# Four table stages of a graph network: loops written out by tile, five row buffers, longer leads, and the table's rows made by ScalarE

## The diff under test

Table stages alone change, and what the next stage reads of them.

- The loops over 50 tiles are written out for every engine (`staggered`), without the hardware loop.
- ACT's body makes the table's row: it reads the product from PSUM, with the tile's scale as a per-partition operand (tab1: none). DVE's `emit` is gone. For tab3 DVE keeps the addition to x (`add3`), under a semaphore of its own, and the second half of the product goes to a bank of its own (`beside`).
- `rows` has five buffers. The turned columns of tab0 and tab1 go from PSUM to `node_cols` itself, and GpSimd's copy is gone; tab2 and tab3 have a ring of five `cols`.
- Leads: DVE change 15, measure 14, gather 13, norm 11, add 0; ACT root 9, relu 5, copy 2, emit 0; PE turn 2, body 0.
- In `aggregate`, PE reads `node_cols` as it is; the copy to `root_cols` and its semaphore are gone.

```diff
+def staggered(count, *steps):
+    most = max(lead for lead, _ in steps)
+    for at in range(-most, count):
+        for lead, f in steps:
+            if 0 <= at + lead < count:
+                f(at + lead)
...
-                            pe.wait_ge(s_taken, i + 1)
-                            pe.wait_ge(s_rooted, i + 1)
+                            if i:
+                                pe.wait_ge(s_rooted, i)
                             for c in (0, 1):
-                                pe.matmul(side[0:P, 0:D], root_cols[:, c * P:(c + 1) * P], root_w[:, c, :],
+                                pe.matmul(side[0:P, 0:D], node_cols(net, i)[:, c * P:(c + 1) * P], root_w[:, c, :],
...
-                        act.wait_ge(s_rooted, i + 1)
-                        act.activation(root_cols[:, :], node_cols(net, i), ACT.Copy).then_inc(s_taken, 1)
...
-        rows = [ph.sb(f"rows{b}", [P, D]) for b in (0, 1)]
-        cols = [ph.sb(f"cols{b}", [Q, 2 * P]) for b in (0, 1)]
+        rows = [ph.sb(f"rows{b}", [P, D]) for b in range(STORE)]
+        ring = [ph.sb(f"cols{b}", [Q, 2 * P]) for b in range(STORE if not keep else 0)]
...
-                if keep:
-                    def kept(t, b, turn):
-                        pool.wait_ge(s_copied, t + 1)
-                        pool.tensor_copy(node_cols(net, t), cols[b % 2][:, :]).then_inc(s_kept, 1)
...
+                def relu(t):
+                    if t % STORE == 0:
+                        act.wait_ge(s_norm, t // STORE + 1)
+                    if t >= STORE:
+                        act.wait_ge(s_turned, t - STORE + 1)
+                    stage(act, t, rows[t % STORE]).then_inc(s_staged, 1)
...
+                def emit(t):
+                    act.wait_ge(s_product, t + 1)
+                    if t >= RING and t % STORE == 0:
+                        act.wait_ge(s_stored[t // STORE % 2], 16 * (t // RING))
+                    if t >= RING and init:
+                        act.wait_ge(s_init, t - RING + 1)
+                    act.activation(slot(t), product[t % 2][0:P, 0:D], ACT.Copy,
+                                   scale=1.0 if scale is None else scale[:, t:t + 1]).then_inc(s_emitted, 1)
...
-                for_tiles(act, T, copy, ahead=((8, root), (2, relu)), ring=RING, turns=True)
+                staggered(T, (9, root), (5, relu), (2, copy), (0, emit))
...
                     pe.wait_ge(s_copied, t + 1)
+                    if t >= 2:
                         pe.wait_ge(s_emitted, t - 1)
+                        if after:
+                            pe.wait_ge(s_after, t - 1)
+                    products(pe, cols(t), product[t % 2], beside[t % 2]).then_inc(s_product, 1)
...
-                for_tiles(pe, T, body, ahead=((1, turn),), ring=RING, turns=True)
+                staggered(T, (2, turn), (0, body))
...
-                ahead = ((9, measure), (8, gather), (6, norm))
-                for_tiles(dve, T, body, ahead=((10, change),) + ahead if by is not None else ahead, ring=RING, turns=True)
+                def add(t):
+                    dve.wait_ge(s_product, t + 1)
+                    after(dve, t, beside[t % 2]).then_inc(s_after, 1)
+                steps = ((14, measure), (13, gather), (11, norm))
+                if by is not None:
+                    steps = ((15, change),) + steps
+                if after:
+                    steps += ((0, add),)
+                staggered(T, *steps)
```

More of the change, by code:

```diff
@@ L782, in _ @@
             def _(act):
-                if root:
-                    act.sem_inc(s_rooted, 1)
                 def body(i, tile, last):
-                    if root and tile:
-                        act.wait_ge(s_rooted, i + 1)
-                        act.activation(root_cols[:, :], node_cols(net, i), ACT.Copy).then_inc(s_taken, 1)
[L791 to L794, removed]
+                    if root and tile and not to_x:
+                        act.wait_ge(s_root, i + 1)
+                        act.activation(node_root(net, i), side[0:P, 0:D], ACT.Copy).then_inc(s_rooted, 1)
                     if split:
@@ L830, in node_root, with table_stage @@
     return node_row(net.acc[:, T * D:2 * T * D].rearrange("p (t d) -> p t d", d=D), t)
-def table_stage(net, tag, table, load, stage, products, emit, make_w=None, by=None, keep=True, clear=None,
-                clear_sums=False, init=False):
+def table_stage(net, tag, table, load, stage, products, scale, make_w=None, by=None, keep=True, clear=None,
+                clear_sums=False, init=False, after=None):
     RING = 2 * STORE
     with net.phase(tag) as ph:
-        rows = [ph.sb(f"rows{b}", [P, D]) for b in (0, 1)]
-        cols = [ph.sb(f"cols{b}", [Q, 2 * P]) for b in (0, 1)]
+        rows = [ph.sb(f"rows{b}", [P, D]) for b in range(STORE)]
+        ring = [ph.sb(f"cols{b}", [Q, 2 * P]) for b in range(STORE if not keep else 0)]
         out = [ph.sb(f"out{b}", [P, STORE, D]) for b in (0, 1)]
         stats, mv, nothing = ph.sb("stats", [P, RING, 6]), ph.sb("mv", [P, RING, 2]), ph.sb("nothing", [P, D])
-        turned, product, made = net.bank[0:2], net.bank[2:4], net.bank[4]
+        turned, product, made, beside = net.bank[0:2], net.bank[2:4], net.bank[4], net.bank[5:7]
         s_w, s_made, s_w_ready = ph.sem("w"), ph.sem("made"), ph.sem("w_ready")
@@ L853, in table_stage, with cols, slot, last_of_group @@
         s_staged, s_turned, s_copied = ph.sem("staged"), ph.sem("turned"), ph.sem("copied")
[L854 to L856 removed]
+        s_product, s_emitted, s_init, s_after = ph.sem("product"), ph.sem("emitted"), ph.sem("init"), ph.sem("after")
+        s_stored, s_clear, s_zero = [ph.sem("stored0"), ph.sem("stored1")], ph.sem("clear"), ph.sem("zero")
         loads = load(None, ph, None)
         acc = net.acc_view(D)
[L860 to L862 removed]
+        def cols(t):
+            return node_cols(net, t) if keep else ring[t % STORE][:, :]
+        def slot(t):
+            return out[t // STORE % 2][:, t % STORE, :]
         def group(table_2d, t):
[L865 removed]
+            return table_2d[:, t - (STORE - 1):t + 1]
+        def last_of_group(t):
+            return t % STORE == STORE - 1
         with ph.block() as block:
@@ L870, in _ @@
                 load(sp, ph, s_w)
-                def body(g, b, first):
+                for g in range(T // STORE):
                     sp.wait_ge(s_emitted, STORE * g + STORE)
-                    sp.dma_start(tiles_of(table, STORE * g), out[b][:, :, :]).then_inc(s_stored[b], 16)
-                for_tiles(sp, T // STORE, body)
+                    sp.dma_start(tiles_of(table, STORE * g), out[g % 2][:, :, :]).then_inc(s_stored[g % 2], 16)
                 for b in (0, 1):
@@ new lines, in copy @@
+                def copy(t):
+                    act.wait_ge(s_turned, t + 1)
+                    if not keep and t >= STORE:
+                        act.wait_ge(s_product, t - STORE + 1)
+                    act.activation(cols(t), turned[t % 2][:, 0:2 * P], ACT.Copy).then_inc(s_copied, 1)
+                def emit(t):
[6 more added lines that the diff above has]
+                                   scale=1.0 if scale is None else scale[:, t:t + 1]).then_inc(s_emitted, 1)
@@ L1725, in relu_norm, with two_products @@
                                   scale=net.rstd[:, ds(t, 1)])
[L1727 removed]
+        def two_products(pe, cols, po, beside):
             for c in (0, 1):
```

105 lines of the change are left out of this document (35 added, 70 removed).

## What the kernel has to compute

```
h = relu(layernorm(x));  x = x + L0(h)    # (h * 1/sqrt(deg_out)) @ W_gc, summed over edges, + h @ W_res, experts, batch norm
h = relu(layernorm(x));  x = x + L1(h)    # (h @ w_neigh.T) summed over edges / deg, + h @ w_self.T
h = relu(layernorm(x));  x = x + L2(h)    # h @ (W_conv W_lin), scaled by the degree with loops, summed, scaled
h = relu(layernorm(x));  x = x + L3(h)    # y = h @ lin1 (gathered by edge), s = h @ sc (added to x), edge products
```

## Baseline

| | us |
|---|---|
| median of 3 runs | 7148.84 (7143.23 to 7172.1) |
| the profiled execution | 7161.93 |
| its span in the trace | 7160.4 |
| first to last table row, tab0, tab1, tab2, tab3 | 115.0, 113.2, 128.8, 157.8 |

### One profiled run, no edit

How to read it: one execution, slowest core, us unless ns; L and a number is a source line. 1 busy time by engine, 2 the same in 40 slices (tenths; PEclk the granted TensorE clock), 3 DMA queues, 4 the chain that set the end, 5 groups by cost and what they waited for, 6 DMA issues and landing times. The chain is left out here.

```text
span 7160.4 us, 108405 instructions
## 1 busy us (share of the span) xinstructions
PE 5677.4 (79%) x22527; PEld 3639.6 (51%) x22527; DVE 4076.5 (57%) x12903; ACT 1747.1 (24%) x5772; POOL 3739.3 (52%) x4098
## 2 busy tenths in 40 slices
PE   3578878750899945777786688888669999999999
PEld 3444444340688723444443433333357777777777
DVE  8656666671111154555555455555447777777777
ACT  0110000011222202000000200000136666666666
POOL 0157777705322272777775377777414444444442
PEclk9977777755899957777776755556569999999999
DMA  4033333312899821444444233333312222222222
GB/s 194 24 92 106 105 105 105 105 16 60 287 320 321 271 69 46 113 113 113 113 113 88 69 105 105 105 105 105 66 42 71 73 73 73 73 73 73 73 73 71
DMA packets 532967, 771.27 MB, mean 108 GB/s; under 512 B 309632, under 2 KB 371786, under 8 KB 531469
## 3 DMA queue, kind: packets, MB, share of 16 engines
q0 software_dynamic: 198688, 483.47, 24.2%
q1 hardware_dynamic: 288093, 253.58, 11.6%
q10 hardware_dynamic: 45952, 31.72, 1.4%
HBM read 677.13 MB, written 97.84 MB: 108 GB/s over the span
## 5 line engine op out<-in xcount | busy, mean ns | idle before, releaser
L769 PE MATMUL bank<-agg_msg,agg_hot 128*125 128x256 f32 (+1 forms) x4992 | 2328.5, 580 | 636.3 <-DMA agg_msg<-table,agg_idx 397.9
L671 POOL DMA_INDIRECT agg_msg<-table,agg_idx x2496 | 2366.4, 948 | 778.8 <-issue 651.8
L769 PEld LDWEIGHTS bank<-agg_msg,agg_hot 128*125 128x125 f32 x4992 | 1083.3, 262 | 1858.7 <-DVE agg_hot L688 1359.3
L700 DVE TENSOR_TENSOR acc<-acc,bank 125x256 f32 x2496 | 1051.2, 421 | 978.1 <-PE bank L769 964.3
L1604 POOL DMA_INDIRECT tp_src<-table,tp_idx x832 | 790.6, 950 | 1004.6 <-DVE tp_idx L1672 862.4
L1623 ACT ACTIVATE tp_hots<-tp_hot,tp_attr 128x125 f32<-128x125 f32 x3328 | 1047.1, 387 | 0.2 <-issue 0.2
L1685 DVE TENSOR_TENSOR acc<-acc,bank 125x512 f32 x832 | 572.4, 688 | 415.8 <-PE bank L1651 291.8
L688 DVE TENSOR_SCALAR agg_hot<-iota_i,dst_w 128x126 f32<-128x126 f32 x2496 | 736.6, 296 | 0.0
L1651 PEld LDWEIGHTS bank<-tp_msg,tp_hots 128*125 128x125 f32 x4992 | 685.7, 190 | 48.1
L1651 PE MATMUL bank<-tp_msg,tp_hots 128*125 128x128 f32 x4992 | 690.4, 275 | 0.0
L1639 PE MATMUL bank<-tp_fc,tp_hid 64*128 64x256 f32 x1664 | 587.6, 434 | 0.0
(11 more groups left out here) (272 smaller groups left out, 5701.9 us busy)
## 6 DMA issues: line engine op xcount, KB each, us to landing
acc<-in_L_w_laid_dram SPq DMA_DIRECT2D x162, 512.0 KB, 4.3
acc<-in_L_gnn_w_dram SPq DMA_DIRECT2D x162, 512.0 KB, 6.3
agg_msg<-table,agg_idx POOLq DMA_INDIRECT x2496, 2.8
table<-tab_out SPq DMA_DIRECT2D x40, 625.0 KB
token_rows<-prep_zero SPq DMA_DIRECT2D x9, 2304.0 KB
ffn_rows<-token_rows POOLq DMA_DIRECT2D x162, 128.0 KB, 5.0
expert_rows<-ffn_res ACTq DMA_DIRECT2D x162, 128.0 KB, 6.0
tp_scal<-scal_parts SPq DMA_DIRECT2D x832, 18.0 KB
```

The lines of the kernel that those rows point to most:

```text
L671: pool.indirect_dma_start(out=msg[PER * g + r][:, 0:D], out_offset=None, in_=table[:, :], in_offset=bass.IndirectOffsetOnAxis(ap=idx[g][:, ...
L700: dve.tensor_tensor(row, row, bank[0:P, 0:D], ALU.add).then_inc(s_add, 1)
L769: pe.matmul(net.bank[w % BANKS][0:P, 0:sums], hot[w % HOTS][:, 0:P], msg[w][:, :], start=True, stop=True).then_inc(s_sum, 1)
```

## Expected

In-order waiting, not a full engine, was taken to bound the table stages; gains of 49, 52, 63 and 61 us (tab0 to tab3), 225 together, took 7148.8 to 6924 us. Range 6885 to 7030 us; the forecast's own 6885 to 7000, chance 0.68.

## Measured

New time over old: 0.9668, so faster.

| | us |
|---|---|
| before, median of 4 runs | 7146.03 (7141.83 to 7172.1) |
| after, median of 4 runs | 6917.69 (6895.76 to 6924.36) |
| ratio | 0.9668 (95%: 0.9636 to 0.97) |
| profiled executions, before and after | 7161.93 and 6920.9 |

A forecast was written before the change was run, and what follows sets the result against it.

The forecast's parts named there:

- the order: Table stages: no engine fills them, in-order queues make engines wait and the pipeline empties once per group; 514.8 us to work on.
- Who sets the pace: tab0 to tab2: ScalarE's summed work sets the pace, 1.1 to 1.25 us a tile, just above TensorE's 1.08.
- Once per group: Table stages: ScalarE waits for VectorE between root and first relu; 0.83 us charged for each of 8 roots.
- A row's price: Table row on ScalarE: 0.40 us with a scale operand, including about 0.11 for width; 0.26 us in tab1.
- Starts: Start of each stage: TensorE still at 2.12 us a tile, five tiles at 0.8 us each, 4 us.
- tab3's stop: tab3: root delays addition, product and row; row possible 2.5 us after root, 0.65 us for each of 8 groups, 5 us.
- the 9 that I took for the clock: tab3: TensorE's clock may fall in the once-per-group gaps; about a quarter of 120 against 88 us, 9 us.
- Costed at nothing: VectorE's rows, GpSimd's and ScalarE's column copies and written-out code priced at zero; at most 41 us hidden in the aggregations.
- The clock did not stay low: Rival, table stages: TensorE's clock stays low and binds at 2.12 us a tile, 7066 us; chance 0.14.
- ScalarE as the wrong engine: Rival, table rows: a row on ScalarE costs 0.49 us everywhere, 25 us of gain go, 6949 us; chance 0.08.
- Lockstep: Rival, table stages: ScalarE's row finds its product unfinished every tile, 2.84 us a tile, 7204 us; chance 0.03.
- The stores: Rival, table stages: 12 us stores leave no gain, 7149 us, chance 0.03; in part, up to 100 us lost, 0.04.

The follow-up runs named there:

- experiment 2: The changed kernel with the old short leads, rows still on ScalarE, five row buffers and written-out code kept: 7330.9 us, ratio to before 1.0266.
- experiment 3: The changed kernel with the old short leads and table rows made by VectorE again: 7117.8 us, ratio to before 0.9952.
- experiment 6: The changed kernel with each table row made twice by ScalarE, once into a buffer nobody reads: 6963.4 us, ratio to before 0.9744.
- experiment 7: The changed kernel with VectorE making the table rows again, long leads kept: 6899.7 us, ratio to before 0.9650.
- experiment 8: The changed kernel with ScalarE's square root at lead 11 instead of 9: 6888.8 us, ratio to before 0.9637.
- experiment 5: The changed kernel with GpSimd's copy of turned columns and ScalarE's copy in the aggregations put back: 6926.2 us, ratio to before 0.9691.
- experiment 1: The kernel before with only its table-stage loops written out: 7115.0 us, ratio to before 0.9948.
- experiment 9: On one chip: the change again 6915.3 us, with rows on VectorE 6909.2, with root at lead 11 6895.0, with both edits 6893.9.

## Review

### Why the prediction was right, and where it was not

*The number.* It fits better than its parts. The stages gained 243.6 us and not 225, yet the median lies only 6 us under the forecast and the profiled execution 16 under its own (6920.9 against 6937). The sum took over that the profiled execution of the kernel before lay 13 us above its median; after the change it lies 3 above. Where these 10 us lie can't be read from one trace of each, so that much of the fit is luck. The low end of the range is not what its terms give either: 6924 - 45 is 6879, not 6885.

*Where the time is lost.* Right: the gain lies in the four stages and what bound them was the order. That the leads carry it was not said as a step of its own, and experiments 2 and 3 show it. With the rows on VectorE the stages take 493 us with short leads and 263 with long ones, with the rows on ScalarE 701 and 271. Five buffers are worth 60 us of that, and only behind the leads. All leads were changed together; which of them carries the gain was not taken apart.

*Who sets the pace.* Between its start and its drain, the sum took each of tab0 to tab2 by ScalarE's work alone. Experiments 6 and 7 show that ScalarE and TensorE are level: a second row on ScalarE adds 11 to 17 us a stage, while taking the rows away from it changes tab0 to tab2 by 2 us at most.

*Once per group.* The stretch from root to relu was charged at 0.83 us; the timeline of tab0 shows 0.79 (320.76 to 321.55), of which ScalarE is idle 0.45. Its size was right, but in tab0 to tab2 a level TensorE stands behind it: an earlier root gives back 2.8 us over these stages (experiment 8), and 24 idle stretches of 0.45 would be 11.

```profile
319.29 0.50 ACT L923 ACTIVATE tab_out<-bank,root_out 125x256 f32<-125x256 f32 x1
...
319.65 0.63 ACT L1725 ACTIVATE tab_rows<-x_res,nmr,rstd 125x256 f32<-125x256 f32 x1
...
320.76 0.34 ACT L901 ACTIVATE rstd<-tab_mv,eps 125x5 f32<-125x5 f32 x1
...
321.35 0.16 DVE L977 SCALAR_TENSOR_TENSOR nmr<-tab_mv,rstd 125x5 f32<-125x5 f32 x1
...
321.55 0.60 ACT L1725 ACTIVATE tab_rows<-x_res,nmr,rstd 125x256 f32<-125x256 f32 x1 [0.45 <-DVE nmr L977]
```

*A row's price.* The term was 0.40 us; the same rows show 0.36 from start to start (319.29 to 319.65). The Trainium skill, "ScalarE: Activation LUTs", section "What ACT_TABLE_LOAD costs", gives about 93 ns for a per-partition operand, from which the prediction's estimate of 0.35 us came, and the trace agrees: a row lasts 483 ns with the operand and 391 without. My 0.11 us for width was too much: 147 scaled rows at 0.04 make 6 of the 19 us by which the stages came out below their forecast (271.2 against 290).

*Starts.* I charged five tiles at 2.12 us. It is two to three in tab0 and tab1 and fewer in tab2 (2.16 and 1.50 us, then 1.08); in tab1, from the starts of the transposes of successive tiles, the tiles take 2.15, 2.12 and 1.28 us:

```profile
2676.69 0.65 PE L938 MATMUL bank<-ident,tab_rows 125*128 125x125 f32 x2 [0.66 <-ACT acc L915]
...
2678.84 0.62 PE L938 MATMUL bank<-ident,tab_rows 125*128 125x125 f32 x2
...
2680.96 0.58 PE L938 MATMUL bank<-ident,tab_rows 125*128 125x125 f32 x2
...
2682.24 0.38 PE L938 MATMUL bank<-ident,tab_rows 125*128 125x125 f32 x2
```

At 0.8 us each, as the prediction counted, some two and a half tiles fewer are 2 us a stage, about 8 over four: with the row's price 14 of the 19.

*tab3's stop.* The mechanism was right, its split among the terms was not. The timeline of two groups, the second one from its root on:

```profile
5001.73 0.47 ACT L923 ACTIVATE tab_out<-bank,ra 125x256 f32<-125x256 f32 x1 [0.59 <-PE bank L1782]
...
5008.05 0.33 ACT L901 ACTIVATE rstd<-tab_mv,eps 125x5 f32<-125x5 f32 x1
...
5008.41 0.19 DVE L975 RECIPROCAL rstd<-rstd 125x5 f32<-125x5 f32 x1 [1.69 <-ACT rstd L901]
...
5008.90 0.46 DVE L1791 SCALAR_TENSOR_TENSOR x_res<-bank,rb,x_res 125x192 f32<-125x192 f32 x1
...
5009.51 0.76 PE L1781 MATMUL bank<-tab_w,tab_cols 128*125 128x128 f32 x2 [2.13 <-DVE x_res L1791]
...
5010.49 0.64 PE L1781 MATMUL bank<-tab_w,tab_cols 128*125 128x128 f32 x2
...
5011.59 0.47 ACT L923 ACTIVATE tab_out<-bank,ra 125x256 f32<-125x256 f32 x1 [1.52 <-PE bank L1782]
...
5012.62 0.41 PE L1781 MATMUL bank<-tab_w,tab_cols 128*125 128x128 f32 x2
```

VectorE stands at the reciprocal until ScalarE's root, the addition stands behind it, TensorE 2.13 us behind the addition. The products after this gap take 0.62 to 0.76 us a pair, at a granted clock of 0.50 from 5009.4 to 5012.5, and the pair at 5012.62 takes 0.41. I had priced a tile's product at the higher clock, 1.0 us; from 5009.51 on it takes 2.0. So the row came 3.54 us after the root instead of 2.5, and ScalarE waited 1.52 us instead of 0.65.

This holds for half of the groups. Behind the eight roots between the rows, the first row waits 0.58 to 0.59 us in the first four groups, as the 0.59 at 5001.73, and 1.46 to 1.52 in the last four. In the first four the product behind the gap still runs at the higher clock (0.38 to 0.46 us a pair); in three of them the clock falls just behind it, and later rows wait another 0.3 to 0.7 us each. All of ScalarE's waits for products in the eight groups make 11.6 us. The term that was mis-sized is the 5 us, and the 9 that I took for the clock beside it covered that: 14 us charged, about 2 more than was waited. All terms that hang on this stop, 8 x 0.83 for the root, 5 for the addition and 9 for the clock, make 21 us, and experiment 8 takes 18 out by one lead, with the clock at 1.00 afterwards.

*Costed at nothing.* The two copies: right (experiment 5), and the 41 us that might have hidden in the aggregations are not there. VectorE's rows: right for tab0 to tab2. The written-out loops: wrong. The sentence that this code "was there already for the first and last ten tiles" was no reason; alone it takes 31 us out of the stages (experiment 1). The sum did not suffer, as each stage was priced by what it does afterwards and not by adding up gains.

*The rivals.* The clock did not stay low: once under way, tab0's transposes stand 1.12 us apart (318.63 to 319.75), with tab0's clock at 1.00. ScalarE as the wrong engine: not by its price, since tab0 to tab2 are as long with the rows on either engine; in tab3 it costs 10 to 11 us (experiments 7 and 9) while the stop is there, and gains 7 where it is not. The Trainium skill, "ScalarE: Activation LUTs", section "Rules for kernel authors", would multiply on VectorE; these runs agree with it in tab3 before the root is moved, and nowhere else by more than 2 us. Lockstep is real, and needs only the old leads under ScalarE's rows (experiment 2). The stores were seen for 0.6 us in tab0 and 1.9 in all four stages.

### What to carry to other kernels

Take the lead of each step from what stands behind it in the same engine's queue: a wait for work that this very step lets begin closes a chain at every tile, and buffers do not open it. An engine that is level with another loses nearly all of an added load (59 of 64 us here) and gains nothing from a load taken away (tab0 to tab2, within 3 us either way), so ask of both before moving work. Where one engine is last in a stop once per group, look for the one step whose lead can be raised, and price what follows the stop at the clock that the rows behind such a gap show: here it was the lower one in half of the groups.

### What was not expected of the hardware

TensorE's clock can stay at the lower level while the profile shows the engine busy without a gap. After tab3 the edge stage begins at 0.50, and how long it stays there differs between executions of code that the edits do not touch. Windows of 20 us, the change again:

```profile
5070.00:5090.00 20.00, 16.43 (x45) 10.72 (x46) 7.44 (x22) 7.57 (x27) 3.78 (x4) 0.50 0.19 43
5090.00:5110.00 20.00, 20.00 (x77) 14.18 (x75) 10.34 (x29) 8.93 (x32) 5.71 (x6) 0.67 0.17 41
5110.00:5130.00 20.00, 20.00 (x108) 14.57 (x107) 15.72 (x45) 14.00 (x49) 9.52 (x10) 1.00 0.30 75
```

and the rows on VectorE again:

```profile
5080.00:5100.00 20.00, 20.00 (x61) 14.04 (x60) 8.41 (x23) 7.17 (x25) 5.33 (x6) 0.50 0.14 34
...
5120.00:5140.00 20.00, 20.00 (x58) 13.42 (x58) 8.95 (x26) 8.07 (x29) 5.66 (x6) 0.50 0.18 45
5140.00:5160.00 20.00, 20.00 (x79) 14.16 (x80) 11.61 (x33) 9.77 (x35) 5.71 (x6) 0.72 0.19 46
5160.00:5180.00 20.00, 20.00 (x109) 14.60 (x108) 15.16 (x43) 13.51 (x49) 9.58 (x10) 1.00 0.27 69
```

The first row of the second kernel stands as far behind tab3 as the second row of the first. Busy 20.00 of 20 us in both, TensorE does 61 and 58 instructions in a window at 0.50, and 108 at 1.00. From tab3's last row to the end of the span the first took 1857.1 us and the second 1893.2: over the fourteen traces this distance runs from 1847.7 to 1893.7 us, where the three distances between table stages move by 6 us at most. Why it differs stays open. An edit of 10 us cannot be read from the whole time of one run.
